# Attention on one core: probabilities made key-major by a second score matmul, projections spread over 29 heads

**Profile.** One profiled execution on the slowest core, in us unless ns is written; L12 is line 12 of the kernel. 1 busy time (PEld: TensorE's weight loads), 2 busy tenths in 40 slices (PEclk: granted clock), 3 DMA queues, 4 the chain that ended last, 5 costly groups with the idle time before them and its releaser, 6 DMA issues. The chain is left out here.

```text
span 1037.2 us, 19260 instructions
## 1 busy us (share of the span) xinstructions
PE 822.1 (79%) x5724; PEld 581.3 (56%) x5724; DVE 699.4 (67%) x1515; ACT 519.5 (50%) x1574; POOL 307.2 (30%) x361
## 2 busy tenths in 40 slices
PE   4558988889889889789889777769688179999930
PEld 1235656656556657456566545434377168888830
DVE  3148868788778888788788887363677046666645
ACT  1136645656456556556556564353466046666610
POOL 2301311212212212212212100373677714444420
PEclk9969989999989999999889999986889679999975
DMA  7240430430430432412403640703000023333259
GB/s 230 70 119 15 117 88 1 122 99 31 109 84 32 109 80 58 127 39 70 129 22 78 150 125 1 233 10 114 31 25 25 27 60 94 90 95 92 91 181 340
DMA packets 78118, 93.76 MB, mean 90 GB/s; under 512 B 34815, under 2 KB 66728, under 8 KB 74810
## 3 DMA queue, kind: packets, MB, share of 16 engines
q1 hardware_dynamic: 68282, 76.68, 27.2%
q0 software_dynamic: 5504, 11.54, 3.1%
q10 hardware_dynamic: 4224, 4.19, 1.2%
HBM read 61.73 MB, written 30.67 MB: 89 GB/s over the span
## 5 line engine op out<-in xcount | busy, mean ns | idle before, releaser
L579 ACT ACTIVATE probs<-s_b,nmax 128x512 f32<-128x512 f32 (+3 forms) x512 | 263.2, 526 | 241.0 <-PE t_b L476 146.5
L652 DVE TENSOR_REDUCE nmax<-s_b 128x1 f32<-128x512 f32 (+3 forms) x512 | 216.9, 483 | 83.8 <-PE s_b L464 81.7
L661 DVE COPY probs_t<-t_b 128x512 f32<-128x512 f32 (+1 forms) x384 | 206.6, 593 | 1.3 <-PE t_b L476 0.6
L461 PE MATMUL s_b<-ks,qs 96*128 96x512 bf16 (+3 forms) x512 | 136.4, 319 | 84.0 <-ACT probs L579 42.5
L476 PE MATMUL t_b<-ident,probs 128*128 128x128 f32 x1280 | 176.1, 289 | 1.5 <-DVE probs_t L661 1.5
L1353 PE MATMUL ebank<-ew_hi,split 128*128 (+1 forms) x624 | 151.6, 306 | 12.3 <-DVE x L1527 6.4
L476 PEld LDWEIGHTS t_b<-ident,probs 128*128 128x128 f32 x1280 | 150.8, 150 | 4.2 <-ACT probs L579 1.4
L461 PEld LDWEIGHTS s_b<-ks,qs 96*128 96x128 bf16 x512 | 51.2, 100 | 165.6 <-ACT probs L579 90.8
L1353 PEld LDWEIGHTS ebank<-ew_hi,split 128*128 128x128 f32 (+1 forms) x624 | 108.3, 192 | 29.8 <-issue 19.9
L579 ACT ACTIVATION_READ_ACCUMULATOR probs<-s_b,nmax 128x1 f32 x512 | 103.9, 203 | 0.0
L464 PE MATMUL s_b<-causal,ident_b 128*128 128x128 bf16 x512 | 101.8, 229 | 0.0
(11 more groups left out here) (185 smaller groups left out, 1211.2 us busy)
## 6 DMA issues: line engine op xcount, KB each, us to landing
stack_d<-arena SPq DMA_DIRECT2D x16, 768.0 KB, 5.9
arena<-yr_d SPq DMA_DIRECT2D x16, 512.0 KB, 10.2
arena<-in_w_dram SPq DMA_DIRECT2D x9, 704.0 KB, 4.4
qs<-stack_d SPq DMA_DIRECT2D x16, 384.0 KB
ks<-stack_d SPq DMA_DIRECT2D x16, 384.0 KB
arena<-disp_d SPq DMA_DIRECT2D x36, 128.0 KB, 2.6
arena<-in_x_t_dram SPq DMA_DIRECT2D x8, 512.0 KB, 3.5
qs<-stack_d SPq DMA_DIRECT2D x16, 256.0 KB
```

The source lines that it names most:

```text
L461: nc.tensor.matmul(s_b[u][:, at:at + (qt + 1) * P], qs[:, h, qt * P:(qt + 1) * P], ks[:, h, 0:(qt + 1) * P], start=True, stop=False)
L579: nc.scalar.activation(probs[:, h % 2, UNIT_AT[u] + at:UNIT_AT[u] + at + n], s_b[u][:, at:at + n], ACT.Exp, bias=nmax[:, h % 2, qt:qt + 1] ...
L652: v.tensor_reduce(nmax[:, slot, qt:qt + 1], s_b[u][:, at:at + (qt + 1) * P], AX_X, ALU.max, negate=True).then_inc(max_ready, 1)
L661: v.tensor_copy(probs_t[:, (h // GH) % 2, h % GH, u * S:u * S + n], t_b[u][:, 0:n]).then_inc(turned_out, 1)
```

**Timings so far.**

| what | before |
|---|---|
| median of 3 runs | 1039.74 us |
| the profiled execution's own time | 1038.97 us |
| its span in the profile | 1037.2 us |
| PE busy (TensorE matmul) | 822.1 us (79%), 5724 matmuls |
| DVE busy (VectorE) | 699.4 us (67%) |
| ACT busy (ScalarE) | 519.5 us (50%) |
| POOL busy (GpSimd) | 307.2 us (30%) |
| DMA queue q1 | 76.68 MB, 27.2% of 16 engines |

**Reference program.**

```python
def attn(x, gamma, beta, w_qkv):              # x: 8 x 512 x 256, after the conditional low-rank block
    mu = jnp.mean(x, axis=-1, keepdims=True)
    var = jnp.mean(jnp.square(x - mu), axis=-1, keepdims=True)
    xn = (x - mu) * jax.lax.rsqrt(var + 1e-5) * gamma + beta
    qkv = jnp.einsum('bne,fe->bnf', xn, w_qkv)
    q, k, v = map(to_heads, jnp.split(qkv, 3, axis=-1))    # b h n d
    sim = jnp.einsum('bhqd,bhkd->bhqk', q * d ** -0.5, k)
    sim = jnp.where(causal_mask, -jnp.finfo(sim.dtype).max, sim)
    attn = jax.nn.softmax(sim, axis=-1)
    return jnp.einsum('bhqk,bhkd->bhqd', attn, v)          # back to b n (h d)

x = x + attn(cond(x, cond_512, ...), ...)
x = x + ffn(cond2(x, cond_512, ...), ...)     # two experts of eight per row, and a shared one
```

**Patch.** The maxima stay, and feed a second score matmul whose output has keys on the partitions. Its contraction has 99 rows: the 96 of before and three rows that hold the negated maxima in three bf16 parts on the query side and ones on the key side. ScalarE takes exponentials of it straight into `probs_t`, without a bias and without sums. GpSimd clears the entries above the diagonal. The sum of a row comes from a column of ones beside the values. Per four heads the maxima are turned by one matmul, split by VectorE and GpSimd, and loaded into the three rows by transfers that ScalarE issues. The second scores run `HEAD_LAG` = 8 heads behind the first. Query and key stacks have three half-batch slots instead of two. The projections of a batch are spread from 13 heads before to 11 heads after the head where they all began, and loops are written out. The three broadcast transfers of 48, 32 and 16 rows for the query copies are kept.

```diff
-STEPS = ("MD", "MU", "DN", "UP0", "UP1", "XT0", "XT1", "QK0", "QK1", "V0", "V1", "QK2", "QK3")
-SLOTS = (("MD",), ("MU",), ("DN",), ("UP0",), ("UP1",), ("LN", "XH"), ("XT0",), ("XT1",), ("QK0",), ("QK1",),
-         ("V0",), ("V1",), ("QK2",), ("QK3",), (), ())
+PROJECT = {"MD": -13, "MU": -12, "DN": -11, "UP0": -10, "UP1": -9, "LN": -4, "XH": -4, "XT0": -3, "XT1": -1,
+           "QK0": 1, "QK1": 2, "QK2": 8, "V0": 9, "V1": 10, "QK3": 11}
+FIRST_OUT, FIRST_IN, SECOND_OUT, NEXT_ROWS = 3, 8, 12, -26 + 16
+HEAD_LAG = 8
...
-    qs = sb("qs", [KROWS, H, S], BF16)
-    ks = sb("ks", [KROWS, H, S], BF16)
+    qs = sb("qs", [KROWS + SHIFT, RINGS, HALF, S], BF16)
+    ks = sb("ks", [KROWS + SHIFT, RINGS, HALF, S], BF16)
...
+    STEPS = range(min(PROJECT.values()) - H, HEADS + LAG + GH)
+    at_step = {s: [] for s in STEPS}
+    for n in range(B):
+        for name, lead in PROJECT.items():
+            at_step[H * (n - 1) + lead].append((n, name))
...
+            def half_in(n, half):
+                first = (2 * n + half) * HALF
+                since(sp, t_full, 3 * (first - RINGS * HALF + HALF))
                 sp.wait_ge(stack_out[half], 16 * (n + 1))
...
+            def shift_split(q):                                   # GpSimd
+                pool.wait_ge(proj_free, proj(q, "SH") + 1)
+                g.tensor_copy(shift_p[:, q % 2, 1, :], shift_r[:, q % 2, :]).then_inc(shift_second, 1)
+                pool.wait_ge(shift_second, q + 1)
+                g.tensor_tensor(shift_p[:, q % 2, 2, :], shift_r[:, q % 2, :], shift_p[:, q % 2, 1, :], ALU.subtract
+                                ).then_inc(shift_done, 1)
+            def clear_future(g):                                  # GpSimd
+                tile = probs_t[:, g // GH % 2, g % GH, :]
+                pool.wait_ge(exp_done, 3 * (g + 1))
...
+                g_.affine_select(out=first, in_=first, compare_op=ALU.is_ge, fill=0.0, base=0,
+                                 pattern=[[0, 3], [1, P]], channel_multiplier=-1).then_inc(future_cleared, 1)
+                last = tile[:, S + (S - P):2 * S]
+                g_.affine_select(out=last, in_=last, compare_op=ALU.is_ge, fill=0.0, base=0,
+                                 pattern=[[1, P]], channel_multiplier=-1).then_inc(future_cleared, 1)
...
-                    since(pe, exp_done, 4 * (g - 1) + UNIT_DONE[u])
+                    since(pe, max_ready, 4 * (g - 1) + UNIT_DONE[u])
...
-            def turn(g, slot):
-                pe.wait_ge(exp_done, 4 * (g + 1))
+            def scores_by_key(g):
+                if g % GH == 0:
+                    q = g // GH
+                    pe.wait_ge(shift_in[q % 2], 16 * SHIFT * (q // 2 + 1))
                 for u, unit in enumerate(T_UNITS):
-                    since(pe, turned_out, 3 * (g - 1) + u + 1)
+                    since(pe, exp_done, 3 * (g - 1) + u + 1)
                     for kt, at in unit:
-                        for qt in range(kt, NQ):
-                            first = P_AT[qt] + kt * P
-                            last = nc.tensor.transpose(t_b[u][:, at + (qt - kt) * P:at + (qt - kt + 1) * P],
-                                                       probs[:, slot, first:first + P], ident[:])
+                        last = nc.tensor.matmul(t_b[u][:, at:at + S - kt * P],
+                                                ks[:, ring(g), g % HALF, kt * P:(kt + 1) * P],
+                                                qs[:, ring(g), g % HALF, kt * P:S], start=True, stop=True)
                     last.then_inc(t_full, 1)
+            def shift_turn(q):
+                since(pe, proj_free, proj(q, "SH"))
+                pe.wait_ge(max_ready, 4 * GH * (q + 1))
+                nc.tensor.matmul(proj_b[0:GH * NQ, 0:P], nmax[:, q % 2, :], ident[:], start=True, stop=True
+                                 ).then_inc(proj_full, 1)
...
+            for s in STEPS:                                       # TensorE
+                if 0 <= s < HEADS:
+                    scores(s)
+                if 0 <= s - LAG < HEADS:
+                    scores_by_key(s - LAG)
+                if weighed(s - 1) is not None:
+                    fold_group(weighed(s - 1))
+                for n, name in at_step[s]:
+                    project(n, name)
+                if shift_of(s) is not None:
+                    shift_turn(shift_of(s))
+                if weighed(s) is not None:
+                    weigh_group(weighed(s))
...
-                        nc.scalar.activation(probs[:, h % 2, UNIT_AT[u] + at:UNIT_AT[u] + at + n],
-                                             s_b[u][:, at:at + n], ACT.Exp,
-                                             bias=nmax[:, h % 2, qt:qt + 1],
-                                             accum_out=rsum[:, (h // GH) % 2, qt, h % GH:h % GH + 1]
-                                             ).then_inc(exp_done, 1)
+                    nc.scalar.activation(probs_t[:, group % 2, g % GH, u * S:u * S + m], t_b[u][:, 0:m], ACT.Exp
+                                         ).then_inc(exp_done, 1)
...
+            def shift_rows(q):                                    # ScalarE
+                act.wait_ge(shift_done, q + 1)
+                g = q * GH
+                for a in range(SHIFT):
+                    act.dma_start(qs[KROWS + a:KROWS + a + 1, ring(g), g % HALF:g % HALF + GH, :],
+                                  shift_p[:, q % 2, a, :]).then_inc(shift_in[q % 2], 16)
...
-                    v.tensor_copy(probs_t[:, (h // GH) % 2, h % GH, u * S:u * S + n], t_b[u][:, 0:n]
-                                  ).then_inc(turned_out, 1)
+            def shift_split(q):                                   # VectorE
+                dve.wait_ge(proj_full, proj(q, "SH") + 1)
+                since(dve, shift_in[q % 2], 16 * SHIFT * (q // 2))
+                since(dve, shift_done, q - 1)
+                v.tensor_copy(shift_p[:, q % 2, 0, :], proj_b[0:GH * NQ, 0:P]).then_inc(shift_first, 1)
+                dve.wait_ge(shift_first, q + 1)
+                v.tensor_tensor(shift_r[:, q % 2, :], proj_b[0:GH * NQ, 0:P], shift_p[:, q % 2, 0, :], ALU.subtract
+                                ).then_inc(proj_free, 1)
```

More of the change, by code:

```diff
@@ L140, in attention @@
     UNIT_AT = (0, S, 2 * S)
-    P_AT = {qt: UNIT_AT[u] + at for u, unit in enumerate(S_UNITS) for qt, at in unit}
+    COL = 32
+    LAG = HEAD_LAG
+    RINGS = 3
+    STACK = 6 * 16
     x1, ident, zeros, condt, wdec = k.x1, k.ident, k.zeros, k.condt, k.wdec
@@ L209, in attention @@
         sem(n) for n in ("consts_in", "modw_in", "wqkv_in", "x_in", "x_rest_in", "xt_in"))
-    made, ident_ready, mask_ready, fold_made, spare_made = (
-        sem(n) for n in ("made", "ident_ready", "mask_ready", "fold_made", "spare_made"))
+    made, ident_ready, mask_ready, spare_made = (
+        sem(n) for n in ("made", "ident_ready", "mask_ready", "spare_made"))
     cond_in, cond_ready, mod_mul, wmod_ready = (
@@ L239, in has_next @@
[L239 to L260, removed]
@@ L262, in group_of @@
-    def group_of(h):
-        return ((h - 4 - (GH - 1)) // GH) % (H // GH)
+    shift_in = [sem(f"shift_in{i}") for i in range(2)]
+    shift_first, shift_second, shift_done = (
+        sem(n) for n in ("shift_first", "shift_second", "shift_done"))
+    s_full, max_ready, t_full, exp_done, pv_done = (
+        sem(n) for n in ("s_full", "max_ready", "t_full", "exp_done", "pv_done"))
+    future_cleared = sem("future_cleared")
+    v_cleared, ones_ready, ot_ready, fold_done = (
+        sem(n) for n in ("v_cleared", "ones_ready", "ot_ready", "fold_done"))
@@ new lines, in attention, with shift_of, weighed @@
+    inv_ready, norm_ready, x1_add = sem("inv_ready"), sem("norm_ready"), sem("x1_add")
+    STEPS = range(min(PROJECT.values()) - H, HEADS + LAG + GH)
[3 more added lines that the diff above has]
+            at_step[H * (n - 1) + lead].append((n, name))
+    def shift_of(s):
+        q, left = divmod(s - GH - 1, GH)
+        return q if left == 0 and 0 <= q < HEADS // GH else None
+    def weighed(s):
+        g, left = divmod(s - LAG - GH, GH)
+        return g if left == 0 and 0 <= g < HEADS // GH else None
@@ L266, in attention, with ring @@
+    ordinal = {}
+    for s in STEPS:
+        for n, name in at_step[s]:
+            if name not in ("LN", "XH"):
+                ordinal[n, name] = len(ordinal)
+        if shift_of(s) is not None:
+            ordinal[shift_of(s), "SH"] = len(ordinal)
+    def proj(n, name):
+        return ordinal[n, name]
+    def ring(g):
+        return g // HALF % RINGS
     with nc.Block() as block:
@@ L295, in half_in @@
                 for a in range(3):
-                    n = Q_PARTS.count(a)
+                    m = Q_PARTS.count(a)
                     src = q_d[a].rearrange("(d h) s -> d (h s)", d=HD)
-                    sp.dma_start(qs[row:row + n * HD, hh, :], src.unsqueeze(0).broadcast_to([n, HD, HALF * S])
```

(199 more changed lines are left out.)

62 lines of the change are left out of this document (20 added, 42 removed).

**Predicted.** TensorE was taken to set the pace, at 3.5 us a head with hand-over waits. 1039.7 less 132 saved in the heads, plus 15 for drain and start, gave 923, say 922 us, range 872 to 972.

**After the run.** Slower: a run takes 4.3% more time than it did.

The changed kernel takes 1082.4 us (median of 4 runs, 1081.16 to 1092.54), against 1039.8 us for the kernel before in the same session. The ratio is 1.0434, with a 95% interval of 1.037 to 1.0498. I had forecast 922 us.

What follows compares the result with a forecast made beforehand.

Steps and rivals of the forecast that it cites:

- the heads go from 4.53 to 3.5 us: Attention stage: time per head falls from 4.53 to 3.5 us, 1.03 us times 128 = 132 us saved.
- hide in slack: Shift rows through TensorE, VectorE, GpSimd, ScalarE's queue and a DMA: taken to have hidden slack, no term in the sum.
- TensorE's work sets the pace: Attention heads: 89% of 4.53 is 4.05 us; less 1.38 for transposes, plus 0.6 for second scores, gives 3.3.
- short waits on hand-overs: TensorE's waits on projection hand-overs, made short by the spread over 29 heads: 3.3 becomes 3.5 us a head.
- VectorE, put at 2.4 us a head: VectorE's work in the attention heads, without the copies, falls to about 2.4 us a head.
- One term was low: Second set of score matmuls on TensorE: estimate 0.6 us a head, the same columns without the mask.
- the shift rows: Rows landing late behind bulk stack loads: 20 us stall in all 32 groups, about 1,060 us; chance of slower 0.04.
- 133.3 us of idle time ahead of the first scores: Score matmuls' engine idle 133.3 us until exponentials released the score banks; claimed this wait goes.
- The start was put at 3 us: Start of attention: about 3 us lost, as the second batch's projections come ahead of the first head.
- the credit for the spread: Projections spread over 29 heads make waits on their hand-overs short, within 3.5 us a head.
- The drain was put at 12 us more: End of attention: about 12 us lost to eight more drain steps after the last scores.

**Why the prediction was wrong.**

**The main cause.** The forecast let the heads go from 4.53 to 3.5 us, and they went to 4.50. The gain is real, but the path that carries the row maxima to the second scores eats it. With that path left out (no turning matmul, no splits, no row transfers) the kernel took 968.7 us, against 1082.4 us as changed and 1038.9 us before, and the heads went at 3.64 us. The 114 us are for the most part waits in queues that run in order. The work is small beside them: the four instructions of the splits take 0.28 to 0.42 us each, and the turning matmul 0.3 us. The largest piece is ScalarE's issuing of three transfers, about 1.8 us a group, some 58 us in all (estimate, 96 times the median in this row), which the profile doesn't count as busy:

```profile
L632 ACTq DMA_DIRECT2D qs<-shift_p x96: 509/607/1337, 119.4 to 675.6; - x96
```

**Where the path costs.** The pieces are differences of neighbouring runs, so they add up to the 114 us, and another order of leaving out could share them out otherwise. The run at 1040.2 us spread from 1032.2 to 1049.9 us, so the first two are good to some 5 us.

| piece | from | us |
|---|---|---|
| row transfers ahead of exponentials in ScalarE's queue | 1082.4 to 1040.2 us by moving them behind | 42 |
| row transfers themselves, once moved (issuing, landing, ScalarE's wait for the split) | 1040.2 to 1008.9 us without them | 31 |
| turning matmul and splits | 1008.9 to 968.7 us without them | 40 |

In the first, ScalarE waits for the split and then issues three transfers of about 0.6 us each, while exponentials of another head are ready. It stood 127.6 us in 31 such places, a little under half of it issuing (31 times 1.8 us), and TensorE waited in turn for the banks that these exponentials free. In the last, the turning matmul shares a PSUM bank with the projections and stood right behind one in 25 of the 32 groups. Putting turn and splits ahead of the projection brought 1040.2 us down to 1014.4 us, and the idle time ahead of the turn went with it. But VectorE then stood 130.3 us ahead of the splits, in place of 41.7 us, so part of the 46 us still missing to 968.7 us may be the same fault in another queue; that is not shown. The Trainium skill, Perfetto Trace Analysis, section "Tensor Engine Instruction (MATMUL, LD_WEIGHTS)", says that ScalarE, VectorE and GpSimd are strict FIFOs. The trace agrees: exponentials whose scores were in PSUM at about 434.4 us started at 437.02, behind the issuing of the three transfers.

**The step that failed.** The prediction let the path of the maxima hide in slack, so that TensorE's work sets the pace at 3.3 us a head, 3.5 with short waits on hand-overs; its sum has no term for the path. The work was sized nearly right: VectorE, put at 2.4 us a head, was busy 247 of 480 us in the middle, 2.3 us a head. TensorE, without the path, was busy 333 of 380 us in the middle, 3.2 us of 3.64 a head. One term was low: the second scores took 108.3 us in the changed kernel, 0.85 us a head and not 0.6, and 94.7 us, 0.74 us a head, without the path. What has no place in such a sum is where an instruction stands in its queue. It did name the shift rows as the strongest way to a slower kernel, but as late landings of 20 us in each of 32 groups. In the changed kernel TensorE's weight loads waited for a landing in only 3 places:

```profile
  PEld t_b L481: 17.9, 3
```

What it did not see is that the path stops ready work in the queues that it passes. It also read 133.3 us of idle time ahead of the first scores as their engine's; that sum counts matmuls (42.5 us) and weight loads (90.8 us) apart, and the forecast time doesn't use it.

**The start was put at 3 us and measured 28.3.** The start is the time to the first score. The prediction missed the 10.3 us VectorE instruction that writes ones on three partitions, and TensorE's first wait for it. TensorE's first matmul moved from 5.92 to 18.72 us, and moving that wait alone gave 8 us back. It also undersized the second batch's projections ahead of the first head. Undoing the spread brought the first score from 91.1 to 75.3 us, 15.8 us; but the heads slowed by 18 us, and the kernel took 1085.5 us. So the credit for the spread had its match in a start cost that was put too low. (The spread is over 25 steps, from 13 before to 11 after, and not 29 as forecast and title have it.)

**The drain was put at 12 us more and measured 20.** Without the path of the maxima it is 25.0 us from the last first score to the end of attention (550.9 to 575.9), against 13.1 before, which is the 12 us. The rest comes again from the path.

**What stays open.** With the transfers behind the exponentials and the turn ahead of the projection (1014.4 us), the weight loads of second scores still waited for rows 30.7 us in 14 places, the longest 13.7 us. In three traces with row transfers the longest wait (12.7 us as changed, 14.7 us with the transfers moved, 13.7 us here) ended about 23 us after a 3.9 MB weight load had been issued on another queue, and no other was over 4.6 us. How much of the 31 us of the transfers would go if that load came later wasn't tried. A start without the second batch's projections together with the spread in the later heads wasn't tried either.

**What to carry to other kernels.**

When a change hands a small value through several engines, sum the work per engine, then write down each engine's queue for one period and ask at every new wait what ready work stands behind it. Issue a transfer, and take a shared bank, where nothing ready stands behind the wait. A side path that held no engine for more than about 2 us of work per four heads cost 3.6 us a group here (114 / 32), and moving one call in ScalarE's program was worth 42 us. Count the one-time costs too: a fill, projections ahead of the first head and a longer drain gave a loss of 48 us in a stage that is 650 us long.

**What was not expected of the hardware.**

A fill of 3 partitions took as long per element of a partition as one of all 128:

```profile
3.44 1.76 DVE L652 MEMSET vh<- 128x2048 f32 x1 [0.38 <-issue]
...
8.16 10.30 DVE L656 MEMSET ks<- 3x12288 bf16 x1 [2.62 <-issue]
...
18.72 0.76 PE L527 MATMUL proj_b<-modw,cond_cur 128*128 128x128 f32 x2 [18.72 <-DVE ks L656]
```

2048 fp32 elements on each of 128 partitions took 1.76 us (0.86 ns each), and 12288 bf16 elements on each of 3 took 10.30 us (0.84 ns each). The Trainium skill, VectorE: DVE Perf Modes, section "Zero memsets can be issued as uint32 (trn2)", says that a memset takes one cycle per element whatever the dtype. These two rows agree in that both types cost the same per element.

Transfers of 4 KB landed late beside a large one that another engine had issued. From the transfers that the changed kernel issued between 600 and 630 us (KB each, us to landing):

```profile
arena<-in_w_dec_dram SPq DMA_DIRECT2D x1, 3855.0 KB, 32.2
...
qs<-shift_p ACTq DMA_DIRECT2D x3, 4.0 KB, 13.8
```

Row transfers landed in 1.8 us at the median of the kernel and in 13.8 us here. The two traces with the transfers moved show 14.2 and 13.7 us beside the same load. SyncE had issued the half-batch's stack loads (1.5 MB) just ahead of it; no run has the large load elsewhere, so the cause is argued and not shown.

TensorE's granted clock was lower where its idle time was larger. From 120 to 600 us it was busy 423 us at 0.94 of full speed before, and 377 us at 0.90 after. From 404 to 406 us, after 4.2 us of idle time, the granted clock was 0.50 (the 1.2 GHz level), and the 512-column first score took 0.63 us. From 411.8 to 413 us, after 3 us in which TensorE was busy throughout, it was 1.00 (2.4 GHz), and the same matmul took 0.39 us:

```profile
403.84 0.77 PE L527 MATMUL proj_b<-modw,cond_cur 128*128 128x128 f32 x2 [4.23 <-POOL cond_cur L438]
...
404.40 0.63 PE L464 MATMUL s_b<-ks,qs 96*128 96x512 bf16 x1
...
411.84 0.39 PE L464 MATMUL s_b<-ks,qs 96*128 96x512 bf16 x1
```
